# Layer 0 of a four-layer network: folded query and key weights, weights earlier in the DMA queue, row sums by a column of ones

### Which function is being tuned?

```python
t = jnp.swapaxes(x.reshape(b, c, h * w), 1, 2)
q = t @ Wq.T + bq
k = t @ Wk.T + bk
v = t @ Wv.T + bv
scores = jnp.einsum('bnc,bmc->bnm', q, k) * scale
attn = jax.nn.softmax(scores, axis=-1)
out = jnp.einsum('bnm,bmc->bnc', attn, v)
out = out @ Wo.T + bo
return out.reshape(b, c, h, w)
```

### What does the change do?

The query and key weights are multiplied with one another on the chip (two transposes, one product, and two products for the biases), so that scores are (A t + a) against t itself and the k product and its eviction are gone; a bias term that is the same for a whole row, so that the softmax cancels it, is made in the first column of the v product, and `row_max` subtracts it from the row maximum and adds it again. The early weights are second in the DMA queue, images 1 and 2 to 3 follow in two transfers. Group norm 0 is done for image 0, for image 1, and for images 2 and 3 together. A column of ones beside v gives the row sums, the v bias is added at the eviction of v, which moves from ACT to DVE, and `x_bias` on POOL is gone. The diagonals of the depthwise taps move from ACT to POOL. The order of work is new on every engine. The diff, cut:

```diff
+        score_w, score_b = folded[:, 0:C], folded[:, C:C + 1]
+        value_w = folded[:, C + 1:2 * C + 2]
+        value_row = sb("value_row", [C, C + 1])
...
+        vt = sb("vt", [C, B, 2, C + 2])
+        rmax = sb("rmax", [C, B, 2])
         nmax = sb("nmax", [C, B, 2])
         prob = sb("prob", [C, B, 2, N])
-        psum_rows = sb("prob_sum", [C, B, 2])
         rinv = sb("rinv", [C, B, 2])
-        probT = sb("probT", [C, B, 2, 2, C])
+        probT = sb("probT", [C, B, 2, N])
...
             sp.dma_start(xs[0][:, 0, :], x_v[0]).then_inc(x_in[0], 16)
-            sp.dma_start(xs[0][:, 1:B, :], x_v[1:B].rearrange("b c n -> c b n")).then_inc(x_in[1], 16)
             sp.dma_start(ep[:, :], early).then_inc(early_in, 16)
+            sp.dma_start(xs[0][:, 1, :], x_v[1]).then_inc(x_in[1], 16)
+            sp.dma_start(xs[0][:, 2:B, :], x_v[2:B].rearrange("b c n -> c b n")).then_inc(x_in[2], 16)
...
+            nc.gpsimd.memset(vt[:, :, :, C + 1:C + 2], 1.0)
...
+            for i, (name, factor) in enumerate((("bq", SCALE), ("bv", 1.0), ("bo", 1.0))):
+                ins = nc.gpsimd.tensor_scalar(bias_rows[:, i, :], ones[:, :], ep[:, EC[name]], factor,
+                                              ALU.mult, ALU.mult)
+            ins.then_inc(bias_rows_ready, 1)
+            pool.wait_ge(var_ready[0], 2)
+            root(rstd[:, 0, 1:2], ve[:, 0, 1:2]).then_inc(rstd_ready[0], 1)
+            pool.wait_ge(var_ready[0], 3)
+            root(rstd[:, 0, 2:B], ve[:, 0, 2:B]).then_inc(rstd_ready[0], 1)
+            def dw_diagonals():
+                pool.wait_ge(late_in, 16)
+                for tap in range(TAPS):
+                    at = LC["dw"].start + tap
+                    nc.gpsimd.tensor_scalar(dw_diag[:, tap, :], ident[:, :], lp[:, at:at + 1], 1.0,
+                                            ALU.mult, ALU.mult).then_inc(dw_diag_ready, 1)
...
             valid_mask()
+            dw_diagonals()
+            l2_constants()
+            sw_root()
+            conv_weights()
             head_masks()
-            other_roots()
-            x_bias(0)
-            x_bias(1)
-            x_bias(2)
-            x_bias(3)
-            l2_constants()
-            conv_weights()
-            sw_root()
             gn_root(1, 0)
...
+            def wqk_out():
+                act.wait_ge(wqk_mm, 1)
+                nc.scalar.activation(wqk[:, :, :].rearrange("p a c -> p (a c)"), wqk_ps,
+                                     ACT.Copy).then_inc(wqk_ready, 1)
+            def folded_out():
+                act.wait_ge(folded_mm, 1)
+                nc.scalar.activation(folded[:, 0:C + 2], folded_ps[:, 0:C + 2], ACT.Copy,
+                                     scale=SCALE).then_inc(folded_ready, 1)
+                nc.scalar.activation(folded[:, C + 2:2 * C + 2], folded_ps[:, C + 2:2 * C + 2],
+                                     ACT.Copy).then_inc(folded_ready, 1)
+            def value_row_out():
+                act.wait_ge(row_mm, 1)
...
-            act.wait_ge(setup_done, 1)
-            dw_diagonal(0)
-            dw_diagonal(1)
-            dw_diagonal(2)
-            dw_diagonal(3)
+            wqk_out()
+            folded_out()
             q_out(0)
-            dw_diagonal(4)
-            dw_diagonal(5)
-            dw_diagonal(6)
-            setup_out()
-            dw_diagonal(7)
-            dw_diagonal(8)
-            v_out(0)
+            value_row_out()
+            conv_signs()
             q_out(1)
             softmax(0)
             q_out(2)
-            v_out(1)
+            prob_out(0)
+            softmax(1)
             q_out(3)
-            softmax(1)
-            prob_out(0)
+            prob_out(1)
             softmax(2)
-            prob_out(1)
+            prob_out(2)
             softmax(3)
-            prob_out(2)
-            v_out(2)
-            v_out(3)
             prob_out(3)
...
             gn_stats(0, 0)
             gn_aggr(0, 0)
             gn_mean_sq(0, 0)
+            dve.wait_ge(gn_consts, 1)
+            group_out(0, 0)
+            group_var(0, 0)
             dve.wait_ge(x_in[1], 16)
             gn_stats(0, 1)
...
+            gn_aggr(0, 1)
+            gn_mean_sq(0, 1)
+            normalise(0, 0, t0[:, 0, :], 1)
+            group_out(0, 1)
+            group_var(0, 1)
+            dve.wait_ge(x_in[2], 16)
             gn_stats(0, 2)
...
             gn_stats(0, 3)
...
+            gn_aggr(0, 2)
+            gn_aggr(0, 3)
...
+            def v_out(b):
+                if b == 0:
+                    dve.wait_ge(row_ready, 1)
+                dve.wait_ge(v_mm, b + 1)
+                nc.vector.tensor_tensor(vt[:, b, :, 0:C + 1],
+                                        v_ps.rearrange("p (a c) -> p a c", a=2),
+                                        value_row[:, :].unsqueeze(1).to_broadcast([C, 2, C + 1]),
+                                        ALU.add).then_inc(v_ready, 1)
             def row_max(b):
                 dve.wait_ge(s_mm, b + 1)
-                nc.vector.tensor_reduce(nmax[:, b, :],
+                nc.vector.tensor_reduce(rmax[:, b, :],
                                         s_ps[b % 2][:, :].rearrange("p (a c) -> p a c", a=2),
-                                        X_AXIS, ALU.max, negate=True).then_inc(nmax_ready, 1)
-            def rinv_out(b):
-                dve.wait_ge(exp_ready, 2 * b + 2)
-                step(nc.vector.reciprocal(rinv[:, b, :], psum_rows[:, b, :]), "rinv", b)
+                                        X_AXIS, ALU.max, negate=True).then_inc(rmax_ready, 1)
+                dve.wait_ge(v_ready, b + 1)
+                dve.wait_ge(rmax_ready, b + 1)
+                for i in range(2):
+                    term = vt[:, b, i, 0:1]
+                    nc.vector.tensor_scalar(nmax[:, b, i:i + 1], rmax[:, b, i:i + 1], term, term,
+                                            ALU.subtract, ALU.add).then_inc(nmax_ready, 1)
             def x1_out(b):
...
                 dve.wait_ge(o_mm, b + 1)
-                dve.wait_ge(xb_ready, b + 1)
+                step(nc.vector.reciprocal(rinv[:, b, :], o_ps[b][:, C:N + 2:C + 1]), "rinv", b)
                 settle("rinv", b)
                 for par in range(2):
                     side = slice(par * HALF, (par + 1) * HALF)
                     nc.vector.scalar_tensor_tensor(
-                        out=xs[1][:, b, side], in0=o_ps[b][:, side], scalar=rinv[:, b, par:par + 1],
-                        in1=xb[:, b, side], op0=ALU.mult, op1=ALU.add).then_inc(x1_ready, 1)
...
+            v_out(0)
+            row_max(0)
+            other_group_vars()
+            norm0(2)
+            norm0(3)
+            v_out(1)
+            row_max(1)
             sw_stats()
             sw_aggr()
-            other_group_vars()
+            v_out(2)
             sw_variance()
-            k_out(0)
             sw_abs_sum()
-            norm0(1)
-            norm0(2)
-            norm0(3)
-            row_max(0)
-            k_out(1)
-            rinv_out(0)
-            k_out(2)
-            row_max(1)
-            k_out(3)
             row_max(2)
-            rinv_out(1)
-            row_max(3)
-            rinv_out(2)
             x1_out(0)
             x1_stats(0)
+            v_out(3)
+            gn_aggr(1, 0)
+            row_max(3)
+            gn_mean_sq(1, 0)
+            x1_out(1)
+            x1_stats(1)
+            group_out(1, 0)
+            gn_aggr(1, 1)
+            group_var(1, 0)
+            gn_mean_sq(1, 1)
             sw_scale()
-            gn_aggr(1, 0)
-            gn_mean_sq(1, 0)
             sw_products()
-            rinv_out(3)
-            x1_out(1)
-            group_out(1, 0)
-            group_var(1, 0)
-            x1_stats(1)
-            gn_aggr(1, 1)
-            gn_mean_sq(1, 1)
             norm1(0)
             x1_out(2)
+            x1_stats(2)
             group_out(1, 1)
-            x1_stats(2)
+            gn_aggr(1, 2)
             group_var(1, 1)
-            gn_aggr(1, 2)
+            gn_mean_sq(1, 2)
             x1_out(3)
-            gn_mean_sq(1, 2)
             x1_stats(3)
             gn_aggr(1, 3)
             group_out(1, 2)
...
+            def turn_weights():
+                pe.wait_ge(pool_consts, 1)
                 pe.wait_ge(early_in, 16)
...
+                for i, name in enumerate(("wqT", "wkT")):
+                    ins = nc.tensor.transpose(wqk_ps[:, i * C:(i + 1) * C], ep[:, EC[name]], ident[:, :])
+                ins.then_inc(wqk_mm, 1)
+                nc.tensor.matmul(folded_ps[:, C + 2:2 * C + 2], ep[:, EC["wv"]], ep[:, EC["woT"]],
                                  start=True, stop=True)
...
+            def fold_scores():
+                pe.wait_ge(wqk_ready, 1)
+                nc.tensor.matmul(folded_ps[:, 0:C], wqk[:, 0, :], wqk[:, 1, :], start=True, stop=True)
+                nc.tensor.matmul(folded_ps[:, C:C + 1], wqk[:, 1, :], ep[:, EC["bq"]],
+                                 start=True, stop=True)
```

(206 more changed lines are left out.)

11 lines of the change are left out of this document (removed).

### What did one profiled run look like?

The page is one execution under the profiler, slowest core; times in us unless marked ns, Lnnn a source line. Parts: engine busy times, 40 slices in busy tenths (PEclk is TensorE's granted clock), DMA queues, the critical chain, the costliest instruction groups (busy, mean ns, idle before and its releaser), DMA issues. The chain is left out here.

```text
span 70.6 us, 1261 instructions
## 1 busy us (share of the span) xinstructions
PE 60.8 (86%) x371; PEld 51.0 (72%) x371; DVE 50.4 (71%) x183; ACT 37.8 (54%) x110; POOL 31.4 (45%) x73
## 2 busy tenths in 40 slices
PE   3984899999999999759999998099999999999830
PEld 2752788888999958448886887087857978999610
DVE  3949769366488997804359999999989997573520
ACT  5104674948993200093005997792587479966500
POOL 6706869989931136300030048999944432100000
PEclk9999658999999999999999999999999999999999
DMA  0692000000000000000000000000000000002222
GB/s 0 181 391 110 0 0 0 0 0 0 0 0 9 5 0 0 0 0 0 0 9 0 5 5 0 0 0 0 0 0 0 0 5 0 9 0 74 74 74 74
DMA packets 1415, 1.81 MB, mean 26 GB/s; under 512 B 128, under 2 KB 1152, under 8 KB 1408
## 3 DMA queue, kind: packets, MB, share of 16 engines
q1 hardware_dynamic: 1408, 1.73, 7.2%
HBM read 1.20 MB, written 0.52 MB: 24 GB/s over the span
## 5 line engine op out<-in xcount | busy, mean ns | idle before, releaser
L318 POOL TENSOR_TENSOR gn_rstd<-gn_var_eps,minus_half 128x1 f32<-128x1 f32 (+1 forms) x14 | 9.1, 650 | 13.8 <-DVE gn_var_eps L713 13.7
L1171 PE MATMUL bank<-warm 128*128 128x256 bf16 x67 | 9.8, 303 | 1.2 <-POOL warm L303 1.2
L1315 PE MATMUL bank<-x,dw_diag 128*128 128x256 f32 x40 | 9.5, 385 | 0.3 <-DVE x L930 0.3
L1171 PEld LDWEIGHTS bank<-warm 128*128 128x128 bf16 x67 | 7.2, 110 | 2.7 <-POOL warm L303 1.2
L1315 PEld LDWEIGHTS bank<-x,dw_diag 128*128 128x128 f32 x40 | 7.3, 189 | 1.5 <-DVE x L930 0.6
L501 ACT ACTIVATE signs<-res,bn_shift,bn_scale 128x256 bf16<-128x256 f32 x4 | 2.2, 594 | 6.8 <-DVE bn_shift L890 6.8
L388 POOL TENSOR_TENSOR act_sum<-act_taps 128x256 f32<-128x256 f32 x4 | 3.2, 809 | 4.8 <-ACT act_taps L527 4.8
L1287 PE MATMUL bank<-signs,conv_blocks 128*128 128x256 bf16 x36 | 4.3, 276 | 1.2 <-ACT signs L501 1.2
L1287 PEld LDWEIGHTS bank<-signs,conv_blocks 128*128 128x128 bf16 x36 | 3.4, 97 | 2.1 <-issue 1.6
L1250 PE MATMUL bank<-k,q 128*128 128x256 f32 x16 | 4.8, 427 | 0.0
L510 ACT ACTIVATE h_neg<-h,bn_shift 128x256 f32<-128x256 f32 x4 | 1.9, 496 | 5.2 <-DVE bn_shift L881 5.2
(11 more groups left out here) (150 smaller groups left out, 164.2 us busy)
## 6 DMA issues: line engine op xcount, KB each, us to landing
out<-x SPq DMA_DIRECT2D x4, 128.0 KB, 1.7
late_params<-in_late SPq DMA_DIRECT2D x1, 404.5 KB, 4.3
x<-in_x SPq DMA_DIRECT2D x1, 384.0 KB, 3.6
early_params<-in_early SPq DMA_DIRECT2D x1, 258.0 KB, 3.8
x<-in_x SPq DMA_DIRECT2D x1, 128.0 KB, 2.1
```

Source lines behind the costliest of these rows:

```text
L318: return nc.gpsimd.tensor_tensor(out_ap, in_ap, minus_half[:, 0:n], ALU.pow)
L1171: nc.tensor.matmul(bank[:, 0:N], warm[:, 0:C], warm[:, :], start=True, stop=True)
L1315: ins = nc.tensor.matmul(dw_ps[b], dw_diag[:, tap, :], xs[2][:, b, dy:dy + H, dx:dx + W], start=(tap == 0), stop=(tap == PE_TAPS - 1))
```

### What were the times without the change?

| | |
|---|---|
| median of 2 runs | 72.7 us (72.12 to 73.27) |
| the profiled execution | 72.28 us, span 70.6 us |
| mean granted TensorE clock, share of full | 0.976 |
| busy: PE, DVE, ACT, POOL | 60.8, 50.4, 37.8, 31.4 us |

### What happened to the run time?

New time over old: 1.0346, so slower.

The kernel after the change takes 75.01 us (median of 11 executions, 74.43 to 75.44), the kernel before, timed beside it, 73.19 us. The ratio is 1.0346, 95% interval 1.0281 to 1.041: slower. (The ratio leaves disturbed executions out, so it isn't the quotient of the two medians.) The profiled execution took 75.35 us and its span is 73.5 us; before it was 72.28 and 70.6.

The account below looks back on a forecast made before the run. The prediction took POOL to become what ends last. To 72.7 us it added 2.1 us for the later `x1_out(2)`, 0.9 us of serial DVE work and 0.7 us for the clock, 3.7 us in all: 76.4 us, range 74.2 to 78.8.

Parts of the forecast that it names:

- all three terms of the sum: Added to 72.7 us: 2.1 us for the later `x1_out(2)`, 0.9 us of serial DVE work, 0.7 us for the granted clock.
- The main cause: Layer 0 to 1: POOL's constants delay the first root of layer 1, so `norm1(0)` on DVE holds `x1_out(2)`; 2.1 us.
- POOL's queue: On POOL, between root of images 2 and 3 and first root of layer 1: masks, diagonals, constants, weights, a root; 11.8 us.
- Where that queue starts: On POOL in layer 0: the root of images 2 and 3 ends at 13.0 us, and all constants stand behind it.
- The row maximum of image 0: In layer 0: about 1 us earlier than before, ending with its two small operations at 11.4 us.
- The delay of `x1_out(2)`: On DVE, end of layer 0: it starts after `norm1(0)` at 25.8 us instead of 23.70, 2.1 us later.
- DVE's work in series behind it: On DVE after `x1_out(2)`: what follows is in series, with two reciprocals now in line; an estimated 0.9 us.
- The clock: On TensorE: after about 2 us idle the granted clock could drop during valid taps and convolution; 0.7 us on the mean.
- The other side: POOL's queue empty by 22 us, `x1_out(3)` 1 us earlier: 71.7 us; chance of faster by over 2% 0.07.

### Why was the prediction right?

The prediction was slower, 76.4 us with a range of 74.2 to 78.8; measured were 75.01 us against 73.19 us. The mechanism came as forecast, the size did not: the forecast added 3.7 us to 72.7 us, and the medians differ by 1.8 us (the ratio is 1.0346). That the kernel before measured 73.19 us and not 72.7 brings the forecast 0.5 us closer, which is luck. In the two profiled executions all three terms of the sum are smaller than forecast.

**The main cause, as forecast:** POOL makes constants for later layers in front of the first group norm root of layer 1, and DVE's `norm1(0)` (the normalisation of image 0 for layer 1), which needs that root, stands in front of `x1_out(2)` (the last step of layer 0 for image 2), which doesn't. After the change POOL reached that root only at 23.45 us, without a gap before it, and DVE stood idle for 1.87 us. With the nine diagonals of the depthwise taps alone moved into POOL's earlier idle time the kernel took 72.61 us (ratio to the kernel before 0.9954), with `norm1(0)` alone moved behind the last `x1_out` 72.79 us (1.0042); both are level with the kernel before. A second, useless set of diagonals on POOL (3.14 us) took it to 79.38 us. The Trainium skill, PSUM — Partial Sum Buffer, section Engine vs sequencer instructions, says that the queues of ScalarE, VectorE and GpSimd are strictly first in, first out; this case's traces agree, as `x1_out(2)`, whose product from TensorE was done at about 21.2 us, started at 24.37 us behind the waiting `norm1(0)`.

**POOL's queue:** the forecast was 11.8 us from the end of the root of images 2 and 3 (in layer 0's group norm) to the first root of layer 1; it was 11.6 us (11.82 to 23.45). That sum of earlier durations held.

**Where that queue starts: 1.2 us too late in the forecast.** The end of the root of images 2 and 3 was put at 13.0 us and was 11.82 us. The row maximum of image 0 was forecast to end at 11.4 us with its two small operations, 1 us earlier than before; it ended at 10.58 us. TensorE was at the full granted clock from 7 to 12 us, where the kernel before read 0.64 (7.3 to 12.0 us), and that was left out of the term; the score products of image 0, before and after, show it:

```profile
10.05 1.63 PE L1250 MATMUL bank<-k,q 128*128 128x256 f32 x4
...
8.27 1.03 PE L1260 MATMUL bank<-t,q 128*128 128x256 f32 x4
```

The other 0.4 us lie in the variances, done 0.46 us after the row maximum (forecast 0.7), and in the root itself, 0.70 us (forecast 0.86). But where the queue starts also differs from one execution to the next: in the kernel with `norm1(0)` moved, whose lists are the same up to there, that root ended at 12.91 us, close to the 13.0 us forecast.

**The delay of `x1_out(2)`: forecast 2.1 us, measured 0.67 us**, mostly because POOL's queue started 1.2 us earlier than forecast. That is the size in the profiled execution; one whose queue starts 1.09 us later, as with `norm1(0)` moved, would have it at about 1.8 us (an estimate: 24.37 + 1.09 - 23.70). **DVE's work in series behind it: forecast 0.9 us, measured 0.63 us** from `x1_out(2)` to the statistics of image 3; 0.4 us of it are the two reciprocals that the forecast named, each 0.20 us up to the next operation's start. Together 1.3 us at the first sign of layer 1 (the convolution's input), forecast 3.0.

**The clock: forecast 0.7 us on the mean, measured 0.32 us in the valid taps** (depthwise products of the mask of valid positions, ahead of the convolution; 4.52 us for twelve records that took 2.84 before) after TensorE's idle 1.8 and 0.7 us. In the profiled execution a second fall, in the depthwise products of image 2, adds 1.2 us (3.65 us instead of 2.40). That one is not the change's: keeping TensorE at work ahead of them made the kernel before faster by 1.6% too. Nor are the falls what makes the kernel slower: five executions of the kernel after read a mean granted clock of 1.0 and took 74.43 to 75.01 us, and the one execution of the kernel before on record at 1.0 took 72.09 us. None of those five was profiled, so what their 2.3 us or more consist of is not shown; a later start of POOL's queue, as above, would fit. The Trainium skill, TensorE: Matmul & The Clock Gate, Part 1, says that the array has two rates, 1.2 and 2.4 GHz, and drops to the lower after idle time; the stretches at a granted clock of 0.61 (28.0 to 32.4 us) and 0.71 (50.0 to 54.0 us) in the kernel after follow such idle time, and the agreement ends there, as a gap of 1.9 us before the depthwise products of image 2 was followed by a fall in three of these profiles (3.65, 4.02 and 3.48 us for ten records) and by none in two others (2.40 us).

**The other side**, 71.7 us if POOL's queue was empty by 22 us, is what the kernel with the diagonals early shows in part: its queue was empty at 20.3 us and it began the convolution 1.2 us before the kernel before, but it took 72.61 us, as the clock fell in the depthwise products (4.02 us instead of 2.40). With TensorE kept at work ahead of them it took 72.09 us, still above 71.7.

### What carries over to other kernels?

When a chain is shortened, look at what its engines do for others: work that was hidden in a wait is bare once it stands behind an instruction that starts later (here two masks, 2 us on POOL: before, most of it lay in the wait for variances that were done at 8.3 us, and the root behind it started at 9.13 us), and an engine with 44% busy time can set the end. In each engine's list, put an instruction that waits for another engine behind the work that doesn't need it, and constants for later stages into the idle time ahead of a wait, not behind it. One move of one call was worth 2.2 to 2.4 us here, more than what all the rest of the change was worth without POOL's delay (some tenths of a microsecond); what the folding alone is worth was not measured.

### What did the runs show of the hardware?

Some small DVE operations took two to three times as long while POOL ran elementwise products. In the kernel after, while POOL made the convolution weights (19.26 to 22.52 us):

```profile
20.66 0.44 DVE L705 SCALAR_TENSOR_TENSOR gn_var_eps<-gn_group 128x1 f32<-128x1 f32 x1
...
21.02 0.43 DVE L691 SCALAR_TENSOR_TENSOR gn_mean_sq<-gn_mean_sq 128x1 f32<-128x1 f32 x1
...
21.74 0.43 DVE L791 TENSOR_TENSOR sw_gamma<-sw,late_params 128x1 f32<-128x1 f32 x1
```

and with the diagonals early, where POOL was done with them:

```profile
20.66 0.19 DVE L705 SCALAR_TENSOR_TENSOR gn_var_eps<-gn_group 128x1 f32<-128x1 f32 x1
...
20.78 0.22 DVE L691 SCALAR_TENSOR_TENSOR gn_mean_sq<-gn_mean_sq 128x1 f32<-128x1 f32 x1
...
21.23 0.15 DVE L791 TENSOR_TENSOR sw_gamma<-sw,late_params 128x1 f32<-128x1 f32 x1
```

From the first of them to the end of the last it is 1.51 us and 0.72 us. The same three took 0.42, 0.43 and 0.43 us in the kernel with `norm1(0)` later, where POOL made the convolution weights at that time too. In the kernel after this hid in the wait for POOL; with POOL early, the 0.79 us saved account for the 0.76 us by which `x1_out(2)` was ahead of its expectation. The Trainium skill, GPSIMD Engine Reference, section Specifications, says that GpSimd shares its path to SBUF with VectorE and that instructions of VectorE with two SBUF inputs contend for it; the three rows are of that kind, and agree. Not every such operation was held up: the square between the last two, which reads one tile twice, took 0.20 and 0.16 us.

The start of a kernel varies, and the granted clock doesn't show it. Four `keep_warm` products in the kernel after:

```profile
4.92 0.60 PE L1173 MATMUL bank<-warm 128*128 128x256 bf16 x4
```

and the same four in the kernel with `norm1(0)` later:

```profile
5.37 1.06 PE L1173 MATMUL bank<-warm 128*128 128x256 bf16 x4
```

Both stretches read a granted clock of 1.00. The first 14 such products take 3.17 us in both (226 ns each), 33 of them later 3.77 us (114 ns): the array starts at about half of its later rate, and when it rises differs from one execution to the next. In this pair the root of images 2 and 3 comes 1.09 us apart.
